# Six PSUM score banks of a decoder layer divided four and two instead of three and three

### What does this kernel compute?

```python
attn = jnp.einsum('bhqd,bhkd->bhqk', q, k) * scale + alibi   # masked above the diagonal
attn = jax.nn.softmax(attn, axis=-1)
out = jnp.einsum('bhqk,bhkd->bhqd', attn, v)
...
scores = jnp.einsum('bhqd,bhkd->bhqk', Q, K) / jnp.sqrt(jnp.float32(D_HEAD))   # 256 x 512 per head
attn = jax.nn.softmax(scores, axis=-1)
context = jnp.einsum('bhqk,bhkd->bhqd', attn, V)
...
x = _layernorm(x + _L0_attn_ref(x, ...))
x = _layernorm(x + _L0_xattn_ref(x, ctx_1024, ctx_1024, ...))
x = _layernorm(x + _L0_ffn_ref(x, ...))
```

### What does the change do?

Bank 4 goes from the second pass to the first. The number of banks of each pass is also the distance, in fills, at which TensorE waits for the reader. `PASS1_BANKS[2]`, which the router uses, stays bank 5.

```diff
-PASS1_BANKS, PASS2_BANKS = (0, 1, 5), (2, 3, 4)
+PASS1_BANKS, PASS2_BANKS = (0, 1, 5, 4), (2, 3)
```

### Where does the old version spend its time?

How to read it: one execution, slowest core, us unless ns; L and a number is a source line. 1 busy time by engine, 2 the same in 40 slices (tenths; PEclk the granted TensorE clock), 3 DMA queues, 4 the chain that set the end, 5 groups by cost and what they waited for, 6 DMA issues and landing times.

```text
span 577.2 us, 11793 instructions
## 1 busy us (share of the span) xinstructions
PE 530.9 (92%) x4097; PEld 302.9 (52%) x4097; DVE 434.0 (75%) x1268; ACT 327.9 (57%) x665; POOL 163.0 (28%) x331
## 2 busy tenths in 40 slices
PE   4977799999989999999999999989999999999993
PEld 3864566766655555545455554654444444444441
DVE  2778678888889878888888888564596686696754
ACT  3652557777767787777778787873522422422220
POOL 3554446666655333131222213100000000000000
PEclk9995989999999999999999999999999999999997
DMA  8898856777765251623334295006306305305300
GB/s 191 220 194 172 209 182 166 152 187 174 167 146 121 64 125 41 120 61 86 86 66 106 40 158 127 9 15 198 105 5 200 112 17 177 110 28 168 133 15 18
DMA packets 51502, 67.44 MB, mean 117 GB/s; under 512 B 6450, under 2 KB 39386, under 8 KB 48730
## 3 DMA queue, kind: packets, MB, share of 16 engines
q1 hardware_dynamic: 50178, 66.09, 46.3%
q10 hardware_dynamic: 1264, 0.59, 0.4%
HBM read 55.39 MB, written 11.27 MB: 115 GB/s over the span
## 4 chain that ended last, share of the span: by engine, by line
PE 48%; issue 32%; DVE 7%; SPq 4%; ACT 3%; POOL 3%; DMA 3%; POOLq 0%; DVEq 0%; ACTq 0%
PE banks L854 14%; PE banks L816 12%; PE banks L833 11%; DMA qks_d<-kc_region 3%; DVE row_max L1368 2%; ACT p_region L1160 2%; PE banks L836 2%; PE banks L872 1%; PE banks L865 1%; PE banks L883 1%; SPq L574 1%; DVE banks L1363 1%; PE banks L1048 1%; PE banks L895 1%; POOL ln_rstd L656 1%
## 5 line engine op out<-in xcount | busy, mean ns | idle before, releaser
L1160 ACT ACTIVATE p_region<-banks 128x512 f32<-128x512 f32 (+1 forms) x384 | 197.0, 564 | 65.7 <-PE banks L833 31.8
L1368 DVE TENSOR_REDUCE row_max<-banks 128x1 f32<-128x512 f32 x256 | 158.3, 682 | 22.3 <-PE banks L816 22.2
L816 PE MATMUL banks<-kc_region,q_region 96*128 96x512 bf16 x256 | 97.5, 382 | 6.4 <-DVE row_max L1368 5.4
L833 PE MATMUL banks<-q_region,kc_region 128*128 128x256 bf16 x512 | 96.2, 272 | 0.8 <-ACT p_region L1160 0.5
L1363 DVE CUSTOM_DVE_ANT_0 banks<-banks,mask_qk 128x256 f32<-128x256 f32 (+1 forms) x256 | 83.2, 391 | 17.0 <-PE banks L816 16.6
L1262 ACT ACTIVATE kc_region<-banks 128x512 f32<-128x512 f32 x64 | 38.2, 597 | 101.4 <-PE banks L1048 100.8
L1556 DVE TENSOR_TENSOR kc_region<-kc_region,banks 128x512 f32<-128x512 f32 x64 | 44.0, 687 | 43.2 <-PE banks L1053 29.8
L854 PE MATMUL banks<-p_region,v_cross 128*18 128x256 f32 x1024 | 67.6, 382 | 0.0
L833 PEld LDWEIGHTS banks<-q_region,kc_region 128*128 128x128 bf16 x512 | 48.7, 98 | 34.1 <-ACT p_region L1160 5.6
L1036 PE MATMUL banks<-kc_region,ks_region 128*128 128x512 f32 x128 | 65.3, 593 | 0.0
L816 PE MATMUL banks<-ks_region,q_region 96*128 96x256 bf16 (+1 forms) x256 | 44.9, 263 | 12.9 <-issue 9.1
(11 more groups left out here) (157 smaller groups left out, 783.7 us busy)
## 6 DMA issues: line engine op xcount, KB each, us to landing
kc_region<-wt_d SPq DMA_DIRECT2D x128, 128.0 KB, 2.9
kc_region<-kc_d SPq DMA_DIRECT2D x24, 384.0 KB
q_region<-qks_d SPq DMA_DIRECT2D x72, 64.0 KB
ks_region<-qks_d SPq DMA_DIRECT2D x24, 192.0 KB
q_region<-qc_d SPq DMA_DIRECT2D x72, 64.0 KB
qks_d<-kc_region SPq DMA_DIRECT2D x16, 192.0 KB, 7.3
kc_region<-in_k_plain SPq DMA_DIRECT2D x3, 896.0 KB
kc_d<-prep_region SPq DMA_DIRECT2D x6, 384.0 KB, 8.0
```

The costliest lines, as they stand in the source:

```text
L816: mm = nc.tensor.matmul(bank[:, at:at + keys], q_stack[0:KMAX, n, h, j * P:(j + 1) * P], k_stack[0:KMAX, n, h, k0:k0 + keys], start=True, ...
L833: mm = nc.tensor.matmul(bank[:, at:at + qs], k_stack[:, n, h, kt * P:(kt + 1) * P], q_stack[:, n, h, 0:qs], start=True, stop=not k.masked)
L1160: nc.scalar.activation(probs[k.name][:, g % 2, h % G, at:at + size], pass2_bank(x, fill)[:, 0:size], ACT.Exp).then_inc(s.p_ready, 1)
L1368: red = nc.vector.tensor_reduce(row_max[:, j, h:h + 1], pass1_bank(x, fill)[:, at:at + keys], AX_X, ALU.max, negate=True)
```

### What were the times without the change?

| | |
|---|---|
| median of 3 runs | 578.59 us (578.11 to 578.61) |
| the profiled execution's own time | 579.05 us |
| its span in the trace | 577.2 us |
| busy in the span: TensorE matmul, VectorE, ScalarE | 530.9, 434.0, 327.9 us |
| VectorE row maxima, cross (L1368), one | 682 ns, 256 of them |
| ScalarE exponentials (L1160), one | 564 ns mean, 384 of them |

### What was predicted before the run?

TensorE was taken to bound the kernel where the change acts. Cross-attention's 20 to 24 us of new waits less 13 us, about 9 us, plus 1 us for self-attention, gave 588 us, range 576 to 599 us.

### Faster or slower?

The edit cost 0.95% of the run time.

With four and two banks the kernel takes 583.5 us (581.49 to 585.68, 5 runs) against 578.11 us (577.59 to 578.61, 5 runs): a ratio of 1.0095, 95% interval 1.0066 to 1.0123, so 4 to 7 us slower. The spans of the two traces are 582.3 and 577.2 us.

What follows compares the result with a forecast made beforehand.

Steps and rivals of the forecast that it cites:

- That TensorE bounds the stage and a bank that is not free stops everything behind it: Cross-attention: TensorE, busy 29.34 of 30 us, works in program order, so a bank not free stops everything behind it.
- The size of one wait: Second-pass fills of one cross-attention burst: with two banks the fourth must wait for ScalarE and starts 0.33 us late.
- Taking this one burst for all 64 of the stage: Cross-attention: 64 bursts of 0.33 us make 21 us of new waits on ScalarE, taken as 20 to 24 us.
- What the further first-pass bank gives back: First-pass weight loads in cross-attention waited 14.8 us for VectorE; four banks can bring back up to some 13 us.
- Self-attention was given 1 us: Self-attention stage: gain and loss are smaller and nearly cancel; 1 us is added to the forecast time.
- The prediction's way to a faster kernel: Second pass: two banks suffice, only the 13 us of VectorE waits count, about 572 us; chance of faster 0.15.

### Why the prediction came near, and which sizes were off

The cause of the 5.4 us: in cross-attention TensorE waits for ScalarE to release one of only two second-pass banks. From the first second-pass fill of that stage to the first matmul of the experts behind it the traces show 208.9 us with three and three banks, 218.8 us with three and two and the freed bank idle, and 215.2 us with four and two: 9.9 us lost, 3.6 us given back by the fourth first-pass bank. That bank gives back another 0.9 us where self-attention passes into cross-attention, and five self-attention batches lose 0.4 us together. That leaves 5.8 us; the medians differ by 5.4 us. With half of each exponential left out the sign turns: four and two banks take 4.9 us less than three and three.

**That TensorE bounds the stage and a bank that is not free stops everything behind it** held. In 30 us of the cross-attention stage ScalarE was busy 23.78 us against 23.88 before, and the kernel still became slower.

**The size of one wait held where it was read.** The prediction took one burst of four second-pass fills and found that its fourth would start 0.33 us late. That burst belongs to heads 12 and 13 of a batch. The same burst in the timeline of after:

```profile
304.78 0.38 PE L833 MATMUL banks<-q_region,kc_region 128*128 128x256 bf16 x2
...
305.22 0.38 PE L833 MATMUL banks<-q_region,kc_region 128*128 128x256 bf16 x2
305.26 1.08 ACT L1160 ACTIVATE p_region<-banks 128x512 f32<-128x512 f32 x2
...
305.91 0.39 PE L833 MATMUL banks<-q_region,kc_region 128*128 128x256 bf16 x2
...
306.40 0.39 PE L833 MATMUL banks<-q_region,kc_region 128*128 128x256 bf16 x2
```

The fourth fill starts 1.62 us after the first, before it was 1.32 us: 0.30 us late, and the pair of heads became 0.31 us longer.

**Taking this one burst for all 64 of the stage was the first step that failed.** It gave 20 to 24 us of new waits; the loss was 9.9 us. The eight bursts of a batch are not alike. With three and two banks they cost, against three and three, 0.00, 0.71, -0.22, 0.14, 0.09, 0.00, 0.32 and 0.18 us, 1.23 us a batch. At heads 0 and 1 values matmuls stand behind each head, two fills at a time, and two banks are enough. At heads 6 to 9 a small group of matmuls for the turned maxima or outputs lies in the middle of the burst and takes up most of the wait. At heads 10 and 11 TensorE waited for VectorE anyway, which does 1.2 us of a layer norm there (L1393, L1338, L1345) before it goes on with the maxima. At heads 2 and 3 a small group lies in the middle too, and the burst loses only 0.13 us; but no values matmuls follow, and the next fill, the first of head 4, loses another 0.57 us. The -0.22 us at heads 4 and 5 is for the most part a wait of about 0.2 us for ScalarE that was there before, at the second fill of head 4, and that now lies in the wait ahead of it; with half of each exponential left out and three and three banks it is gone too (3.35 us for this pair instead of 3.56).

**What the further first-pass bank gives back was the second.** The prediction took it to be up to 13 of the 14.8 us that weight loads of the first pass waited for VectorE; it was 4.5 us. The 14.8 us are idle time of the weight loader, and over a third of it was no wait for a bank. Such rows of after show it (timeline of the weight loads; the load behind the values matmuls, at two places):

```profile
262.37 0.10 PEld L816 LDWEIGHTS banks<-kc_region,q_region 96*128 96x128 bf16 x1 [0.42 <-DVE row_max L1368]
...
271.38 0.10 PEld L816 LDWEIGHTS banks<-kc_region,q_region 96*128 96x128 bf16 x1 [0.42 <-issue]
```

The same 0.42 us stand behind the values matmuls whether VectorE or nothing is named, so VectorE's release is not what sets them. In the trace of before 13 of the 32 waits put down to VectorE are of this kind, 5.5 of the 14.8 us; with four banks 20 of the 23 that remain are. In the same way the 36.3 us of waits for ScalarE after the change stand beside 9.9 us of lost time: a weight load that would have run under earlier matmuls is idle longer than TensorE is late. At the first fill of head 4 the load was idle 0.79 us, and the fill came 0.57 us late; at the fill before it 0.27 us, and it came 0.05 us late.

**Self-attention was given 1 us** of loss; with the change made there alone the kernel took 576.3 us against 578.8 us, a ratio whose interval holds 1, and its batches grew by 0.09 us each.

That the total came near, 583.5 us measured for 588 us forecast, is in part luck. The forecast net loss of 10 us was nearly twice the measured 5.4 us, and it was a difference of two terms that were both too large by a factor of two to three.

**The prediction's way to a faster kernel was real but not open here.** That two second-pass banks suffice and only the gain counts, 572 us, needs a faster ScalarE: with half of each exponential left out, four and two banks took 572.7 us and three and three 577.6 us. The Trainium skill, in "Perfetto Trace Analysis", section "Matmuls", says that independent matmul groups should rotate through different PSUM banks so that one group's evacuation overlaps the next group's matmuls. This trace agrees for both passes: one second-pass bank fewer made a batch of cross-attention 1.23 us longer, one first-pass bank more made it 0.52 us shorter. Which pass a bank should serve was decided here by when the two readers released their banks.

### What carries over to other kernels?

When banks are shared out between two readers, ask for each at which fill it is late within a burst, not which of them is busier: VectorE was busier here (25.35 of 30 us before the change, against 23.88), and ScalarE needed the bank. Do not multiply one burst by their number; list the bursts of one period, for what lies between them (values matmuls, small turns, a copy on the reader) decides whether a missing bank is felt. And take the price of a wait from the spacing of the matmuls, not from the idle time of the weight loader.

### What did the runs show that was not expected?

A fixed 0.42 us of idle time of the weight loader follows the values matmuls of cross-attention, whichever load comes next, bf16 or f32 (62 of 63 places in the trace of before), put down now to VectorE, now to nothing; behind those of self-attention it is mostly 0.21 us. What causes it stays open.

And the cross stage repeats to within hundredths of a microsecond from its third to its seventh batch, while whole runs of the kernel before spread from 572.9 to 581.2 us on one chip. So the batch length shows differences that the run times alone do not resolve, such as the 0.09 us a batch in self-attention.
